# Slice attention: blocks on all four quarters of TensorE, joined weights, and a product moved to GpSimd

## What was changed

The products of weights leave the stage's preparation and are made within the first turn. W_fx is also transposed, and joined with `wqk` and `wvo` into `wfqv`, so that queries and values come straight from the slice means `zt`, beside the slice tokens. Gathering, scores and output are cut into 64x64 blocks in an order that goes round all four quarters of the array, with output banks arranged for it. The probabilities are laid out so that full 128x128 transposes turn them. GpSimd takes the product of the softmax weights with their reciprocal sums, and adds the output bias to H after the first logits. All phases and the period of the lists are new (units are arbitrary: 24 before, 100 after). The diff, cut to its core:

```diff
-    wqk = wb("wqk", [P, P])
+    wqk = wb("wqk", [P, D])
+    wfxT = sb("wfxT", [P, HP, D])
+    wfqv = sb("wfqv", [P, 2, HP, 2, D])
...
+    def join_weights(pe, t):
+        if t == 0:
+            pe.wait_ge(s.wabc, 3)
+            pe.wait_ge(s.wfxtc, 1)
+            for i in range(2):
+                for hp in range(HP):
+                    c = D * hp
+                    for j, r in enumerate(HALVES):
+                        for k in HALVES:
+                            mm = pe.matmul(ps[k, TB + j, HP * D * i + c:HP * D * i + c + D], wfxT[r, hp, :], wvo[r, c:c + D] if i else wqk[r],
+                                           start=True, stop=True)
+            mm.then_inc(s.wfqv, 1)
+
+    def keep_joined(act, t):
+        if t == 0:
+            act.wait_ge(s.wfqv, 1)
+            for i in range(2):
+                src = ps[:, TB:TB + 2, HP * D * i:HP * D * (i + 1)].rearrange("p j (h d) -> p h j d", d=D)
+                nc.scalar.activation(wfqv[:, i], src, ACT.Copy).then_inc(s.wfqvc, 1)
...
@@ -1147,23 +1182,31 @@
         i = NC * t + c
         e = w[c][:].rearrange("p k (h g) -> p (k h) g", g=G)
         dve.wait_ge(s.expd, i + 1)
+        if i >= 2:
+            dve.wait_ge(s.scaled, i - 1)
         nc.vector.tensor_reduce(rec[i % 2][:, 0, :], e, AX.X, ALU.add).then_inc(s.weights, 1)
-        dve.wait_ge(s.weights, 3 * i + 1)
+        dve.wait_ge(s.weights, 2 * i + 1)
         nc.vector.reciprocal(rec[i % 2][:, 1, :], rec[i % 2][:, 0, :]).then_inc(s.weights, 1)
-        dve.wait_ge(s.weights, 3 * i + 2)
-        nc.vector.tensor_tensor(e, e, bcast(rec[i % 2][:, 1, :], G), ALU.mult).then_inc(s.weights, 1)
+
+    def scale_weights(pool, t, c):
+        i = NC * t + c
+        e = w[c][:].rearrange("p k (h g) -> p (k h) g", g=G)
+        pool.wait_ge(s.weights, 2 * i + 2)
+        nc.gpsimd.tensor_tensor(e, e, bcast(rec[i % 2][:, 1, :], G), ALU.mult).then_inc(s.scaled, 1)
 
     def gather(pe, t, c):
 
-        pe.wait_ge(s.weights, 3 * (NC * t + c) + 3)
+        pe.wait_ge(s.scaled, NC * t + c + 1)
         if t and c == 0:
-            pe.wait_ge(s.zt, t)
+            pe.wait_ge(s.voc, t)
         for k in range(2):
             for hp in range(HP):
+                q = D * (HP * k + hp)
                 for b, r in enumerate(HALVES):
-                    q = D * (HP * k + hp)
-                    mm = pe.matmul(ps[:, Z + b, q:q + D], w[c][r, k, P * hp:P * (hp + 1)], xn[t % 2][r, c, k, :],
-                                   start=(c == 0 and k == 0 and hp == 0), stop=(c == NC - 1), skip_group_check=True)
+                    for j, h in enumerate(HALVES):
+                        n = P * hp + G * j
+                        mm = pe.matmul(ps[h, Z + b, q:q + D], w[c][r, k, n:n + G], xn[t % 2][r, c, k, :],
+                                       start=(c == 0 and k == 0 and hp == 0), stop=(c == NC - 1), skip_group_check=True)
         mm.then_inc(s.z, 1)
 
     def turn_weights(pe, t, c):
@@ -1173,12 +1216,12 @@
             pe.wait_ge(s.own, 2 * t)
         for k in range(2):
             for hp in range(HP):
-                mm = pe.transpose(ps[:, TB + k, P * hp:P * (hp + 1)], w[c][:, k, P * hp:P * (hp + 1)], ident[:])
+                mm = pe.transpose(ps[:, UB + k, P * hp:P * (hp + 1)], w[c][:, k, P * hp:P * (hp + 1)], ident[:])
         mm.then_inc(s.turnedw, 1)
 
     def copy_wt(act, t, c):
         act.wait_ge(s.turnedw, NC * t + c + 1)
-        nc.scalar.activation(wt[t % 2][:, c].rearrange("p k h n -> p (k h n)"), banks(TB), ACT.Copy).then_inc(s.wt, 1)
+        nc.scalar.activation(wt[t % 2][:, c].rearrange("p k h n -> p (k h n)"), banks(UB), ACT.Copy).then_inc(s.wt, 1)
 
     def slice_means(dve, t):
         z = ps[:, Z:Z + 2, :].rearrange("p b (k h e) -> p b k h e", k=2, h=HP)
@@ -1205,55 +1248,63 @@
 
     def slice_tokens(pe, t):
         pe.wait_ge(s.zt, t + 1)
+        pe.wait_ge(s.wt, NC * (t + 1))
+        for hp in range(HP):
+            for j, h in enumerate(HALVES):
+                for k, r in enumerate(HALVES):
+                    c = D * (2 * hp + j)
+                    mm = pe.matmul(ps[h, UB + k, P * hp:P * (hp + 1)], wfx[r, c:c + D], zt[r, :, hp, G * j:G * (j + 1)], start=True, stop=True)
+        mm.then_inc(s.st, 1)
+
+    def slice_queries(pe, t):
+        pe.wait_ge(s.zt, t + 1)
         if t:
             pe.wait_ge(s.free, t)
+        else:
+            pe.wait_ge(s.wfqvc, 2)
+        for hp in range(HP):
+            for j, h in enumerate(HALVES):
+                for k, r in enumerate(HALVES):
+                    mm = pe.matmul(ps[h, TB + k, P * hp:P * (hp + 1)], wfqv[r, 0, hp, j], zt[r, :, hp, G * j:G * (j + 1)], start=True, stop=True)
+        mm.then_inc(s.q, 1)
+
+    def slice_values(pe, t):
+
+        pe.wait_ge(s.zt, t + 1)
         for hp in range(HP):
             for j in range(2):
+                c = D * (2 * hp + j)
                 for k, r in enumerate(HALVES):
-                    c = D * (2 * hp + j)
-                    mm = pe.matmul(ps[D * j:D * (j + 1), UB + k, P * hp:P * (hp + 1)], wfx[r, c:c + D],
-                                   zt[r, :, hp, G * j:G * (j + 1)], start=True, stop=True)
-        mm.then_inc(s.st, 1)
+                    for b, h in enumerate(HALVES):
+                        mm = pe.matmul(ps[h, Z + k, c:c + D], zt[r, b, hp, G * j:G * (j + 1)], wfqv[r, 1, hp, j], start=True, stop=True)
+        mm.then_inc(s.vo, 1)
 
     def copy_st(act, t):
         act.wait_ge(s.st, t + 1)
         nc.scalar.activation(flat(st[:]), banks(UB), ACT.Copy).then_inc(s.stc, 1)
 
-    def slice_qv(pe, t):
-
-        pe.wait_ge(s.stc, t + 1)
-        pe.wait_ge(s.wt, NC * (t + 1))
-        for k in range(2):
-            mm = pe.matmul(ps[:, TB + k, :], wqk[:], st[:, k].rearrange("p h b g -> p (h b g)"), start=True, stop=True)
-        mm.then_inc(s.q, 1)
-        for k in range(2):
-            for hp in range(HP):
-                for b in range(2):
-                    c = D * (2 * hp + b)
-                    for r in HALVES:
-                        mm = pe.matmul(ps[r, UB + k, c:c + D], st[r, k, hp, b, :], wvo[r, D * hp:D * (hp + 1)], start=True, stop=True)
-        mm.then_inc(s.vo, 1)
-
     def copy_q(act, t):
         act.wait_ge(s.q, t + 1)
         nc.scalar.activation(flat(qt[:]), banks(TB), ACT.Copy).then_inc(s.qc, 1)
 
     def copy_vo(act, t):
         act.wait_ge(s.vo, t + 1)
-        nc.scalar.activation(flat(vo[:]), banks(UB), ACT.Copy).then_inc(s.voc, 1)
+        nc.scalar.activation(flat(vo[:]), banks(Z), ACT.Copy).then_inc(s.voc, 1)
 
     def slice_scores(pe, t):
+
+        pe.wait_ge(s.stc, t + 1)
         pe.wait_ge(s.qc, t + 1)
-        for k in range(2):
-            for hp in range(HP):
-                for b in range(2):
-                    c = D * (2 * hp + b)
-                    for r in HALVES:
-                        mm = pe.matmul(ps[r, TB + k, c:c + D], qt[r, k, hp, b, :], st[r, k, hp, b, :], start=True, stop=True)
+        for hp in range(HP):
+            for b in range(2):
+                c = D * (2 * hp + b)
+                for k in range(2):
+                    for j, r in enumerate(HALVES):
+                        mm = pe.matmul(ps[HALVES[j ^ k], UB + j, c:c + D], qt[r, k, hp, b, :], st[r, k, hp, b, :], start=True, stop=True)
         mm.then_inc(s.s, 1)
 
     def centre_slices(dve, t):
-        src = banks(TB).rearrange("p (m g) -> p m g", g=G)
+        src = banks(UB).rearrange("p (m g) -> p m g", g=G)
         dve.wait_ge(s.s, t + 1)
         nc.vector.tensor_reduce(tops[:], src, AX.X, ALU.max).then_inc(s.sd, 1)
         dve.wait_ge(s.sd, 2 * t + 1)
@@ -1265,37 +1316,35 @@
 
     def turn_probs(pe, t):
         pe.wait_ge(s.probs, t + 1)
+        pe.wait_ge(s.qc, t + 1)
+        for j in range(2):
+            for hp in range(HP):
+                mm = pe.transpose(ps[:, TB + j, P * hp:P * (hp + 1)], pr[:, j, hp].rearrange("p b g -> p (b g)"), ident[:])
+        mm.then_inc(s.turnedp, 1)
+
+    def copy_pt(act, t):
+        act.wait_ge(s.turnedp, t + 1)
+        nc.scalar.activation(flat(pt[:]), banks(TB), ACT.Copy).then_inc(s.pt, 1)
+
+    def slice_out(pe, t):
+        pe.wait_ge(s.pt, t + 1)
         pe.wait_ge(s.voc, t + 1)
         for k in range(2):
             for hp in range(HP):
-                for b in range(2):
-                    c = D * (2 * hp + b)
-                    for r in HALVES:
-                        mm = pe.matmul(ps[r, UB + k, c:c + D], pr[r, k, hp, b, :], ident[r, r], start=True, stop=True)
-        mm.then_inc(s.turnedp, 1)
-
-    def copy_pt(act, t):
-        act.wait_ge(s.turnedp, t + 1)
-        nc.scalar.activation(flat(pt[:]), banks(UB), ACT.Copy).then_inc(s.pt, 1)
-
-    def slice_out(pe, t):
-        pe.wait_ge(s.pt, t + 1)
-        for k in range(2):
-            for hp in range(HP):
-                for b in range(2):
-                    c = D * (2 * hp + b)
-                    n = 8 * k + 2 * hp + b
-                    for r in HALVES:
```

(102 more changed lines are left out.)

9 lines of the change are left out of this document (removed).

## The program it belongs to

```python
fx_mid = (x @ W_fx + b_fx)                      # 8 heads of 64
x_mid = (x @ W_x + b_x)
slice_weights = softmax((x_mid @ W_slice + b_slice) / clip(temperature, 0.1, 5.0), axis=-1)   # 64 slices
slice_norm = slice_weights.sum(axis=2)
slice_token = einsum('bhnc,bhng->bhgc', fx_mid, slice_weights) / (slice_norm[..., None] + 1e-05)
q = slice_token @ W_q ; k = slice_token @ W_k ; v = slice_token @ W_v
attn = softmax(einsum('bhgc,bhkc->bhgk', q, k) * 64 ** -0.5, axis=-1)
out_slice = einsum('bhgk,bhkc->bhgc', attn, v)
out_x = einsum('bhgc,bhng->bhnc', out_slice, slice_weights)
return out_x @ W_out + b_out
```

## Baseline

| what | value |
|---|---|
| time, median of 3 runs (lowest, highest) | 2537.6 us (2532.32, 2547.28) |
| the profiled execution: its time, span in the profile | 2550.06 us, 2547.9 us |
| busy over the span: TensorE, DVE, ScalarE, GpSimd | 79%, 60%, 41%, 5% |
| slice stage: first and last centring of logits start | 1387.3 us, 1672.9 us |
| one turn, from the transposes of its tokens to those of the next | 1501.03 to 1538.26 us |
| DVE, one product of weights with reciprocals (L1154), x24 | 1.22 us |
| granted TensorE clock, 1470 to 1506, 1506 to 1542 us | 0.72, 0.95 |

### Profiler output for the unedited kernel

One profiled execution on the slowest core, in us unless ns is written; L12 is line 12 of the kernel. 1 busy time (PEld: TensorE's weight loads), 2 busy tenths in 40 slices (PEclk: granted clock), 3 DMA queues, 4 the chain that ended last, 5 costly groups with the idle time before them and its releaser, 6 DMA issues. The chain is left out here.

```text
span 2547.9 us, 66235 instructions
## 1 busy us (share of the span) xinstructions
PE 2019.4 (79%) x29627; PEld 1576.4 (62%) x29627; DVE 1528.1 (60%) x3317; ACT 1038.4 (41%) x1814; POOL 117.9 (5%) x82
## 2 busy tenths in 40 slices
PE   5699778987789877994886888876777777767997
PEld 3566666666566665652774777765666666655775
DVE  7566656666666666564546456545666666664544
ACT  5646656567555676442331233232222222212332
POOL 4000000000000000001001000000000000011000
PEclk8899888998889888896987789897878878875998
DMA  2100001000010000003000000000000000000001
GB/s 79 42 2 3 3 2 39 1 4 3 2 39 1 4 3 2 1 1 81 1 1 1 2 2 2 2 2 1 2 1 2 2 2 2 2 2 1 1 1 25
DMA packets 20625, 23.34 MB, mean 9 GB/s; under 512 B 16773, under 2 KB 18822, under 8 KB 19653
## 3 DMA queue, kind: packets, MB, share of 16 engines
q1 hardware_dynamic: 20344, 19.12, 2.7%
HBM read 17.01 MB, written 2.10 MB: 8 GB/s over the span
## 5 line engine op out<-in xcount | busy, mean ns | idle before, releaser
L573 ACT ACTIVATE fno_V<-ps,fno_wb_col 128x512 f32<-128x512 f32 x256 | 164.3, 687 | 210.6 <-DVE fno_XS L521 210.6
L521 DVE BATCH_NORM_STATS2 fno_XS<-ps 128x6 f32<-128x512 f32 x256 | 165.8, 690 | 131.8 <-PE ps L474 131.8
L322 DVE COPY fno_stage<-ps 128x512 f32<-128x512 f32 x200 | 137.7, 691 | 135.3 <-PE ps L229 130.5
L290 ACT ACTIVATE fno_XS<-ps 32x288 f32<-32x288 f32 x256 | 171.7, 671 | 46.0 <-PE ps L257 37.5
L287 DVE COPY fno_XS<-ps 32x288 f32<-32x288 f32 x256 | 171.9, 672 | 28.0 <-PE ps L257 17.9
L474 PEld LDWEIGHTS ps<-fno_iy,fno_XS 48*128 48x128 f32 x2048 | 124.2, 187 | 103.9 <-issue 103.9
L296 ACT ACTIVATE fno_V<-fno_V,fno_agg 128x512 f32<-128x512 f32 x192 | 148.3, 807 | 4.1 <-DVE fno_agg L557 2.6
L474 PE MATMUL ps<-fno_iy,fno_XS 48*128 48x128 f32 x2048 | 148.7, 285 | 0.0
L471 PE MATMUL ps<-fno_V,fno_conv 64*64 64x512 f32 x1024 | 139.7, 615 | 0.7
L229 PE MATMUL ps<-fno_ident,fno_V 128*128 128x128 f32 x768 | 135.4, 306 | 0.0
L250 PE MATMUL ps<-fno_ident,fno_stage 128*128 128x128 f32 x300 | 67.1, 366 | 79.8 <-DVE fno_XS L287 66.1
(11 more groups left out here) (372 smaller groups left out, 4265.6 us busy)
## 6 DMA issues: line engine op xcount, KB each, us to landing
fno_W<-in_modes SPq DMA_DIRECT2D x4, 2304.0 KB, 8.6
out<-H SPq DMA_DIRECT2D x6, 256.0 KB, 4.7
H<-in_txt SPq DMA_DIRECT2D x4, 256.0 KB, 5.2
fno_V<-in_grid SPq DMA_DIRECT2D x2, 336.0 KB
fno_XS<-in_x SPq DMA_DIRECT2D x1, 512.0 KB
fno_V<-in_lifts SPq DMA_DIRECT2D x1, 512.0 KB
image_tokens<-fno_XS SPq DMA_DIRECT2D x16, 32.0 KB
H<-image_tokens SPq DMA_DIRECT2D x2, 256.0 KB, 3.9
```

What stands on the lines that cost most here:

```text
L290: return nc.scalar.activation(dst, src, ACT.Copy)
L322: nc.vector.tensor_copy(VB[t % 3].rearrange("p t n -> p (t n)"), ps[:, t % 3, :]).then_inc(s_vb, 1)
L521: nc.vector.bn_stats(stats[:, unit(p, s, e), :], ps[:, 4 + 2 * (s % 2) + e, :]).then_inc(s_st, 1)
L573: act.activation(V[:, 2 * p + e, 512 * s:512 * (s + 1)], ps[:, 4 + 2 * (s % 2) + e, :], ACT.Identity, bias=wb_col[:]).then_inc(s_vw, 1)
```

## Expected

TensorE was taken to bound the kernel where the change acts. Some 3.4 us of TensorE work and 2 us of idle time made about 5 us per turn, 40 over eight turns, plus less preparation: 2498 us, range 2468 to 2526.

## Timing with the edit

Faster: a run takes 4.2% less time than it did.

The changed kernel took 2431.0 us (median of 4 runs, 2427.31 to 2435.06), the kernel before 2539.87 us: a ratio of 0.9577, 95% interval 0.9545 to 0.9609, or 109 us less. The forecast was 2498 us, so the direction was right and the size was wrong by a factor of more than two. One execution of a variant (the new order alone, 2569.75 us at a granted clock of 0.838) was in a slower state of the chip and is left out of its ratio.

What follows compares the result with a forecast made beforehand.

Steps and rivals of the forecast that it cites:

- The step that failed: Gather, scores and output: 64x64 blocks cost about 30 ns each, set by the load of weights, so four quarters gain little or nothing.
- The sum of TensorE work: Slice stage: TensorE saves some 3.4 us per turn, from turning the probabilities and from queries and values.
- The 2.2 us counted for the probabilities: Turning the probabilities: 64 small matmuls of 3.25 us become 8 full transposes of 1.09 us, 2.2 us less per turn.
- The second mis-sized term: TensorE's idle time in a turn: 2 us less, counted from queries not waiting and DVE's relief.
- queries that no longer wait: Queries in each turn: no wait for the copied tokens, which had left TensorE idle for 1.14 us.
- a looser way to the probabilities: Scores to transposes: DVE loses three multiplications of 1.2 us, loosening the way where TensorE sat 3.68 us.
- My turn of 37.2 us: Slice stage before the change: one of its eight turns taken as 37.2 us, expected to fall by about 5 us.
- the queries: Queries from joined weights in each turn: same shape as the slice tokens, so 1.10 us in place of 1.98.
- GpSimd's product took 1.91 us: Softmax weights' product on GpSimd: about 1.9 us each, 5.6 per turn, fitting beside a 32 us turn and hidden.
- The way to a slower kernel: Every turn: GpSimd and DVE slow each other, gathers wait, 3 us each above TensorE's saving; 2562 us; slower kernel 0.06.
- The values: Values in each turn: again 64 small instructions, about 1.9 us in place of 2.08.
- Less stands in the preparation: The stage's preparation before the turns: less work stands there; no size given.

## Looking back

### Why the prediction was wrong: it priced the quarters at nothing and the new order at next to nothing

The forecast was 2498 us (2468 to 2526); the kernel took 2431.0 us, against 2539.9 before.

**The main cause.** Two things of like size. The new operations take TensorE work out of a stage that TensorE bounds: with the changed operations in the old order of steps the kernel took 2477.3 us, 63 us less than before. The new order of steps took the remaining 46 us: it keeps TensorE fed while the probabilities are computed (the logits of the third chunk and the values, 1.13 and 1.16 us, now stand there) and asks for GpSimd's products later. Over seven of the eight turns, with the same operations, TensorE idled for 37.5 us in place of 59.9 us, and its granted clock was 0.93 in place of 0.83. The order needs the new operations for this: with the old operations in the new order the kernel took 2528.4 us, 11 us less than before.

**The step that failed: small blocks cost 30 ns each whatever quarter of the array they use, since the load of weights seems to set that.** From 64 instructions in 2.08 us and 32 of double width in 1.90 us I concluded that gather, scores and output would gain little or nothing. The 30 ns were the rate of two quarters at work. With the same instructions in four orders, 64x64 blocks took 53 ns per instruction on one quarter (64 rows by 64 columns of the array) at a time, 30 ns on any two and 18 ns going round four. A gather took 1.16 us in place of 1.90 us, scores and values 1.16 in place of 2.08 us, and the output of one turn 1.9 in place of 3.7 us. The trace before held the clue: the slice tokens, with twice the columns, took 34 ns each on four quarters (32 in 1.10 us), hardly more than 64 columns on two, so four quarters already carried twice the columns in the same time. With only the gather cut into quarters, the kernel before took 2512.0 us, 23 to 28 us less.

The sum of TensorE work was 3.4 us per turn. By rows at full clock it should have been about 7.7 us: 1.0 for the transposed probabilities, 1.8 for queries and values, 2.2 for three gathers, 0.9 for the scores and 1.8 for the output. Measured, TensorE's busy time fell by 11.3 us per turn, from 32.7 to 21.5 us; the rest is mostly the higher clock. The 2.2 us counted for the probabilities were too much by the same reckoning: the 3.25 us of the old turning had been read where the clock was down, and at full clock it takes 2.08 us.

The page "TensorEngine Tiling (Array Packing)" of the Trainium skill, section Key Properties, says that different tiles of the array can load weights and multiply in parallel. The trace agrees (53, 30 and 18 ns on one, two and four quarters); the forecast gave the quarters no price. The Trainium skill's page "TensorE: Matmul & The Clock Gate", Part 3, adds that a load overlaps matmuls in flight only when its row group differs. Here two quarters with the same rows ran at 30 ns, as fast as two with different rows (30 ns) and not at the 53 ns of a single quarter: the measurement decides, and for these 64x64 blocks sharing rows cost nothing.

**What the quarters are worth depends on the rest.** With gather, values, scores and output of the changed kernel put in an order that uses two quarters at a time, TensorE had 24.4 us more work in seven turns and the seven turns took only 10.4 us more; the kernel took 2451.1 us. Once everything else is in place, TensorE has slack. Putting the product of the softmax weights back on DVE cost as much (2455.8 us). In both cases the stage, from its first transposes of tokens to its last addition to H, took 255.0 us against 239.1 us.

**The second mis-sized term: the order of the steps, and the clock with it.** I counted 2 us of idle time per turn for queries that no longer wait and a looser way to the probabilities, and did not read the new phases as a part of the change. TensorE's idle time fell by only 1.3 us per turn (6.6 to 5.4 us): the shorter operations alone raised it to 8.6 us, and the new order took that back. The wait for the copied tokens did not go away, it moved ahead of the scores (1.13 us). The wait for the probabilities fell from 3.68 to 1.54 us, and not from the operations: with the new operations in the old order it was still 3.67 us, whatever DVE had been relieved of. In the new order DVE's relief does count (2.30 us with the product back on DVE). And I priced idle time as its own length. After such a wait the clock stood at 0.50 for some 20 us in one turn of the kernel before (a gather took 3.68 us there in place of 1.90 us), and for some 3 us in the next. My turn of 37.2 us came from a stretch with a clock of 0.95; the average turn took 39.4 us.

**What was right.** The forecast time missed, but some of its parts came out. The transposed probabilities took 1.09 us, and the queries 1.10 us, as said. GpSimd's product took 1.91 us (1.9 said), and TensorE waited for it only 3.7 us in seven turns, so that it stayed nearly hidden; but that is owed to the new order, for in the old one the wait was 13.1 us. The way to a slower kernel, that GpSimd and DVE slow each other, hardly showed: DVE's two centring instructions kept their 1.22 us, and only its normalisation of tokens, with two inputs in SBUF, took 1.10 in place of 0.55 us in three of eight turns. The values took 1.16 us where 1.9 was said: the failed step again. That TensorE bounds the stage held for the kernel before; after the change it is one of several, and which chain of waits sets the 26.8 us turn was not isolated. Neither were the joined weights and the full transposes timed alone.

**Left out of the sum.** "Less stands in the preparation" had no number. It was 5.6 us, and 5.5 us of it came from one instruction: DVE's subtraction of 64x504 took 6.14 us beside GpSimd's bias addition and 0.67 us once that addition came later. The drain of the last turn, from its first transposes to its last addition, shrank from 69.3 to 51.2 us, presumably by the same causes as the turns; it was not taken apart.

### What to carry to other kernels

Read the cost of a small matmul together with the quarters that its neighbours use: for the 64x64 blocks here, going round four quarters made an instruction 1.6 times as fast as on two and 3 times as fast as on one, by order alone, and it paid as long as TensorE was the limit. An idle stretch of TensorE costs more than its length when the clock falls behind it, so the place to fill first is the longest wait of each turn, and a new list of phases in a diff is a part of the change to be priced like any other. After each gain, look again at who is the limit: the last 24 us of TensorE work were worth 10.

### What the runs showed of the hardware

- A 64x64 float32 block with 64 columns, per instruction (a matmul has two): 53 ns on one quarter, 30 ns on two (same rows, same columns or a diagonal), 18 ns on four.
- TensorE's clock was at 0.50 for some 20 us behind an idle time of 3.67 us in one turn of the kernel before, and for some 3 us behind one of 3.68 us in the next. In the new order, with waits of 1.54 and 2.61 us at the same place, the work right behind them ran at full speed (eight transposes in 1.09 us, 64 small ones in 2.08 us); behind the 1.54 us the clock dipped later in the turn, to 0.67 from 1470 to 1474 us.
- A DVE subtraction with two inputs in SBUF took 6.14 in place of 0.67 us beside a GpSimd addition of 5.62 us. The Trainium skill's page "SBUF — State Buffer", section Who interferes with whom, says that a DVE instruction with two SBUF inputs contends with a GpSimd instruction that reads SBUF; the trace agrees. DVE's centring, which reads PSUM and a small SBUF tile, took 1.22 us beside the same GpSimd addition in the changed kernel.
- With the order of steps alone the same program ran at two levels of time, some 2502 and 2529 us; only the granted clock (0.864 and 0.855) tells them apart in the records, and why is open.
